# A two-layer recurrent block on one core: key rotation, key turning, query spreading and the joint of two attentions rearranged

### What does this kernel compute?

```python
def layer0_latent(x):                      # x: 4 x 256 tokens, 256 wide
    q = rmsnorm(x @ wq_a.T, q_a_ln_w) @ wq_b.T            # 16 heads, 128 + 64
    ckv = x @ wkv_a.T
    kv, k_pe = rmsnorm(ckv[..., :64], kv_a_ln_w), ckv[..., 64:]
    q_pe, k_pe = apply_rope(q_pe, cos, sin), apply_rope(k_pe, cos, sin)
    q_abs = einsum('bhsd,hdc->bhsc', q_nope, q_absorb)
    scores = (q_abs @ kv.T + q_pe @ k_pe.T) * SCALE       # causal, softmax
    return (attn @ kv @ out_absorb) @ wo.T

def layer0_gate(x):
    gating = softmax(x @ W_gate.T)                        # 16 ways, best one kept
    k_shared = einsum('bth,bthd->btd', indicator, k)      # 16 columns a token
    v_shared = einsum('bth,bthd->btd', gating_top1, v)
    return softmax(causal(q @ k_shared.T / 4)) @ v_shared # 16 heads of 16

x = x + layer0_latent(ln(x)) * silu(layer0_gate(ln(x)))
x = x + layer1_recurrence(ln(x)) * silu(layer1_experts(ln(x)))
```

### What was edited?

- The rotation of the keys moves ahead of the wait for the inverse roots and does both halves of a row tile in one instruction; the roots are taken in two instructions, each with its own count, where one took both.
- TensorE makes the projections of keys and values in another order, four ahead of the latent transposes and four behind.
- The gate keys (`krep`) are transposed and copied out ahead of the first attention, where it was after its sixth unit; the two PSUM banks of `AB` change places.
- GpSimd fills `no_keys` and `kz` after the gather, where it was before it, and stages the third query tail there; SyncE's write of zeros, which waits for that fill, is issued at that later point, ahead of the swap of the second head pair.
- The 32 transfers that spread the queries go out in four groups of 8 behind the swaps, where two groups of 16 went ahead of them.
- The barrier is gone from all five engines. The first four units of the second attention are interleaved with the end of the first (`OVER = 4`), and GpSimd makes its first query tiles within the last units.
- The first row tiles of the output projection are computed within the end of the second attention.
- The first block of gathered rows of the mixture is transposed one block earlier.

```diff
@@ -294,7 +294,8 @@
...
         QB = (5, 6)
-        AB = (4, 7)
+        AB = (7, 4)
+        OVER = 4
         NP = NH // 2
@@ -349,7 +350,7 @@
...
         downs_in = lambda m: () if m < 2 or m == LASTB + 2 else (LASTB - 1, LASTB) if m == LASTB + 1 else (m - 2,)
-        blocks_in = lambda m: (0, 1) if m == A0 - 1 else (m + 2 - A0,) if A0 <= m < A0 + NBLK - 2 else ()
+        blocks_in = lambda m: (m + 2 - A0,) if A0 - 2 <= m < A0 + NBLK - 2 else ()
         tile_of = lambda m: m if m < A0 else m - NBLK
@@ -362,9 +363,9 @@
...
             load = lambda s, dst, src: eng.dma_start(dst, src).then_inc(sem(s), 16)
+            load("s_ident", ident[:, :], a["c_ident"])
             for h in range(4):
                 load(f"s_x{h}", x_res[:, 2 * h:2 * h + 2, :], x_v[:, 2 * h:2 * h + 2, :])
-            load("s_ident", ident[:, :], a["c_ident"])
             kview = lambda w: w.rearrange("(k p) c -> p k c", p=P)
@@ -402,9 +403,9 @@
...
-            def spread(a_):
-
-                for j in range(4):
+            def spread(a_, heads):
+
+                for j in heads:
                     for k, part in enumerate((q_hi, q_lo, q_hi, q_lo)):
@@ -416,14 +417,14 @@
...
             for n in range(1, NP):
-                if n == 3:
+                swap(n, 0)
+                swap(n, 1)
+                if n == 2:
                     eng.wait_ge(sem("s_cleared"), 32)
                     eng.wait_ge(sem("s_krep"), 1)
-                if 3 <= n < 5:
-                    spread(n - 3)
-                swap(n, 0)
-                swap(n, 1)
-            phase_end(eng, 1)
+                if 2 <= n < 6:
+                    spread(n // 2 - 1, (0, 1) if n % 2 == 0 else (2, 3))
+            eng.wait_ge(mla.s_T, UNITS)
             load("s_wz", wz, kview(a["w_z"]))
@@ -510,11 +511,24 @@
...
             tt(gsm, glog, bc(gm), ALU.subtract).then_inc(sem("s_gsub"), 1)
+            pe_v = praw[:, :, QL + KVL:QL + KVL + ROPE].rearrange("p (b h) c -> p b h c", b=NB)
+            kp_v = kc[:, :, KVL:P].rearrange("p (b h) c -> p b h c", b=NB)
+            rt = [RA[:, 4096 + k * 256:4096 + (k + 1) * 256]
+                  .rearrange("p (b h c) -> p b h c", b=NB, h=2) for k in range(4)]
+            co = rope_tok[:, 0:2, :].unsqueeze(1).broadcast_to([P, NB, 2, 32])
+            si = rope_tok[:, 2:4, :].unsqueeze(1).broadcast_to([P, NB, 2, 32])
             link(tt(oneh, glog, bc(gm), ALU.is_equal))
...
             tell(tt(oneh, io, bc(small[:, 7, :]), ALU.is_equal), "s_onehot")
+            a1, a2 = pe_v[:, :, :, 0:32], pe_v[:, :, :, 32:64]
+            tt(rt[0], a1, co, ALU.mult)
+            tt(rt[1], a2, si, ALU.mult)
+            tt(rt[2], a2, co, ALU.mult)
+            link(tt(rt[3], a1, si, ALU.mult))
+            tt(kp_v[:, :, :, 0:32], rt[0], rt[1], ALU.subtract)
+            tt(kp_v[:, :, :, 32:64], rt[2], rt[3], ALU.add)
@@ -533,25 +547,11 @@
...
             tt(qs[:, :, QL:], praw[:, :, P:QL], rq.unsqueeze(2).broadcast_to([P, NT, QL2]), ALU.mult).then_inc(sem("s_qs"), 1)
+            dve.wait_ge(sem("s_rms"), 2)
             link(tt(kc[:, :, 0:KVL], praw[:, :, QL:QL + KVL], rk.unsqueeze(2).broadcast_to([P, NT, KVL]), ALU.mult))
...
-            pe_v = praw[:, :, QL + KVL:QL + KVL + ROPE].rearrange("p (b h) c -> p b h c", b=NB)
-            nc.vector.tensor_copy(kc[:, :, P:P + KVL], kc[:, :, 0:KVL])
-            kp_v = kc[:, :, KVL:P].rearrange("p (b h) c -> p b h c", b=NB)
-            rt = [RA[:, 4096 + k * 256:4096 + (k + 1) * 256]
-                  .rearrange("p (b h c) -> p b h c", b=NB, h=2) for k in range(4)]
-            for h in range(2):
-                co = rope_tok[:, h, :].unsqueeze(1).broadcast_to([P, NB, 32])
-                si = rope_tok[:, 2 + h, :].unsqueeze(1).broadcast_to([P, NB, 32])
-                a1, a2 = pe_v[:, :, h, 0:32], pe_v[:, :, h, 32:64]
-                tt(rt[0][:, :, h, :], a1, co, ALU.mult)
-                tt(rt[1][:, :, h, :], a2, si, ALU.mult)
-                tt(rt[2][:, :, h, :], a2, co, ALU.mult)
-                link(tt(rt[3][:, :, h, :], a1, si, ALU.mult))
-                tt(kp_v[:, :, h, 0:32], rt[0][:, :, h, :], rt[1][:, :, h, :], ALU.subtract)
-                last = tt(kp_v[:, :, h, 32:64], rt[2][:, :, h, :], rt[3][:, :, h, :], ALU.add)
-            tell(last, "s_kc")
+            tell(nc.vector.tensor_copy(kc[:, :, P:P + KVL], kc[:, :, 0:KVL]), "s_kc")
@@ -610,19 +610,21 @@
...
-            for u in range(UNITS + 3):
+            for u in range(UNITS + OVER):
                 i, l = u // mla.U, u % mla.U
...
                     dve_max(dve, mla, i, l, i == 0)
+                else:
+                    dve_max(dve, gat, 0, u - UNITS, True)
                 if 1 <= u <= UNITS:
                     dve_recip(dve, u - 1, (u - 1) % mla.U)
-                if u >= 3:
+                if 3 <= u < UNITS + 3:
                     dve_turned(dve, mla, u - 3, (u - 3) % mla.U, (u - 7) // 2 + 1 if u >= 7 else None)
-                if u in (2, 3):
-                    sine(1, u - 2)
+                if u in (1, 2):
+                    sine(1, u - 1)
+                if u == 3:
+                    rotated_a(1)
                 if u == 4:
-                    rotated_a(1)
-                if u == 5:
                     rotated_b(1)
@@ -632,7 +634,6 @@
...
                     rotated_b(i + 1)
-            phase_end(dve, 1)
@@ -649,7 +650,8 @@
...
                     u = i * gat.U + l
-                    dve_max(dve, gat, i, l, first)
+                    if not first or l >= OVER:
+                        dve_max(dve, gat, i, l, first)
                     if not (first and l < 3) and l % 4 != 2:
@@ -882,7 +884,8 @@
...
             pool.wait_ge(sem("s_ms"), 1)
-            root(small[:, 4:6, :].rearrange("p a t -> p (a t)"), small[:, 0:2, :].rearrange("p a t -> p (a t)"), 2 * NT, "s_rms")
+            root(small[:, 4, :], small[:, 0, :], NT, "s_rms")
+            root(small[:, 5, :], small[:, 1, :], NT, "s_rms")
@@ -899,10 +902,6 @@
...
-            pool.wait_ge(sem("s_wprep_sb"), 4)
-            nc.gpsimd.memset(no_keys, 0.0).then_inc(sem("s_kz"), 1)
-            pool.wait_ge(sem("s_kz"), 1)
-            nc.gpsimd.tensor_copy(kz, no_keys.unsqueeze(1).broadcast_to([P, 2, TOK])).then_inc(sem("s_kz"), 1)
             pool.wait_ge(sem("s_onehot"), 1)
@@ -911,48 +910,49 @@
...
                     pool.wait_ge(sem("s_late"), LATE)
+                    pool.wait_ge(sem("s_wprep_sb"), 4)
                     stage(0)
...
             cosine(0, 1)
+            stage(2)
+            nc.gpsimd.memset(no_keys, 0.0).then_inc(sem("s_kz"), 1)
+            pool.wait_ge(sem("s_kz"), 1)
+            nc.gpsimd.tensor_copy(kz, no_keys.unsqueeze(1).broadcast_to([P, 2, TOK])).then_inc(sem("s_kz"), 1)
...
+            def heads_in(i, b, at):
+                v = slice(b * S, (b + 1) * S)
+                for w in range(2):
+                    last = nc.gpsimd.tensor_copy(QS[:, w, v], at(QT[w], i, v))
+                last.then_inc(sem("s_slot"), 1)
+            first_heads = lambda b: heads_in(0, b, lambda q, i, v: q[:, i, v])
+
             for u in range(UNITS):
...
                 pool_scale(pool, u, l)
-                if u == 0:
-                    stage(2)
-                if u in (1, 2):
-                    cosine(1, u - 1)
+                if u in (0, 1):
+                    cosine(1, u)
                 if l == 4 and i + 3 < NP:
...
                     cosine(i + 1, 1)
+                if UNITS - 5 <= u < UNITS - 1:
+                    if u == UNITS - 5:
+                        pool.wait_ge(mla.s_S, UNITS - mla.U)
+                        pool.wait_ge(sem("s_spread"), 16 * 2 * NH)
+                    first_heads(u - UNITS + 5)
                 if u in (19, 27):
...
                     keys_in((u - 19) // 8)
-            pool.wait_ge(mla.s_S, 64)
-            pool.wait_ge(sem("s_spread"), 16 * 2 * NH)
-
-            def heads_in(i, b, at):
-                v = slice(b * S, (b + 1) * S)
-                for w in range(2):
-                    last = nc.gpsimd.tensor_copy(QS[:, w, v], at(QT[w], i, v))
-                last.then_inc(sem("s_slot"), 1)
-            first_heads = lambda b: heads_in(0, b, lambda q, i, v: q[:, i, v])
-            first_heads(0)
-            phase_end(pool, 1)
-            for b in range(1, NB):
-                first_heads(b)
-
             with pool.Fori(1, 4) as i:
@@ -1083,19 +1083,22 @@
...
                     copy_abs(0, j, h)
+            for k in range(2):
+                act.wait_ge(sem("s_kshTT"), k + 1)
+                A(kshT[:, 512 * k:512 * k + 512], ps[:, AB[k], :], ACT.Copy).then_inc(sem("s_xbank_read"), 1)
             copy_raw(1, 0, False)
             copy_raw(1, 1, False)
-            for u in range(UNITS + 6):
+            for u in range(UNITS + OVER):
                 i, l = u // mla.U, u % mla.U
+                if u >= UNITS + 2:
+                    copy_out(u - UNITS + 28)
                 if u < UNITS:
```

(88 more changed lines are left out.)

### Where does the old version spend its time?

One profiled execution on the slowest core, in us unless ns is written; L12 is line 12 of the kernel. 1 busy time (PEld: TensorE's weight loads), 2 busy tenths in 40 slices (PEclk: granted clock), 3 DMA queues, 4 the chain that ended last, 5 costly groups with the idle time before them and its releaser, 6 DMA issues.

```text
span 497.3 us, 8329 instructions
## 1 busy us (share of the span) xinstructions
PE 453.3 (91%) x2408; PEld 301.7 (61%) x2408; DVE 317.7 (64%) x1087; ACT 260.7 (52%) x669; POOL 199.1 (40%) x278
## 2 busy tenths in 40 slices
PE   4997997998899999989989989999979999999992
PEld 2754555665567667656666668854546566666562
DVE  5279987468377777869999925447452366423477
ACT  2633226556377676759788840146962267344122
POOL 2089209557467767651111001007801364221230
PEclk9998899899979999999999999999989999999998
DMA  8990270788701101010000049394200011110022
GB/s 274 212 261 0 56 188 0 117 119 107 124 4 43 44 9 35 3 44 2 3 0 0 2 158 388 131 355 152 86 22 21 22 42 44 47 39 21 23 90 100
DMA packets 35784, 42.15 MB, mean 85 GB/s; under 512 B 10176, under 2 KB 29760, under 8 KB 35232
## 3 DMA queue, kind: packets, MB, share of 16 engines
q1 hardware_dynamic: 34640, 38.64, 30.0%
q0 software_dynamic: 1104, 3.02, 1.7%
HBM read 27.22 MB, written 6.04 MB: 67 GB/s over the span
## 4 chain that ended last, share of the span: by engine, by line
PE 57%; DVE 14%; ACT 10%; SPq 9%; issue 6%; POOL 3%; DMA 1%; DVEq 0%; ACTq 0%; POOLq 0%
PE ps L1554 13%; PE ps L1568 7%; SPq L411 6%; PE ps L1483 6%; PE ps L1248 4%; PE ps L1320 3%; PE ps L233 3%; PE ps L226 3%; PE ps L1365 3%; PE ps L1466 3%; ACT R L279 3%; SPq L401 3%; PE ps L225 2%; PE ps L1261 2%; DVE EXP L255 2%
## 5 line engine op out<-in xcount | busy, mean ns | idle before, releaser
L269 POOL TENSOR_SCALAR MB<-MB,ri 128x128 f32<-128x128 f32 (+1 forms) x128 | 68.5, 549 | 46.4 <-DVE ri L261 45.8
L279 ACT ACTIVATE MB<-MB,mx 128x128 f32<-128x128 f32 (+1 forms) x128 | 57.1, 447 | 55.3 <-DVE mx L246 55.0
L246 DVE CUSTOM_DVE_ANT_0 MB<-ps,tables 128x128 f32<-128x128 f32 (+1 forms) x128 | 40.4, 353 | 30.2 <-PE ps L226 29.9
L1554 PE MATMUL ps<-EXP,rope_feat 128*128 x120 | 54.2, 594 | 0.2 <-issue 0.2
L279 ACT ACTIVATE R<-R,mx 128x128 f32<-128x128 f32 (+1 forms) x128 | 48.7, 445 | 9.9 <-DVE mx L246 9.7
L731 DVE TENSOR_TENSOR MB<-MB,ps 128x512 f32<-128x512 f32 x23 | 15.8, 686 | 57.1 <-ACT MB L1228 28.2
L1228 ACT ACTIVATE MB<-ps 128x512 f32<-128x512 f32 x23 | 13.7, 598 | 61.4 <-PE ps L1554 61.3
L255 DVE COPY EXP<-ps 128x384 f32<-128x384 f32 x80 | 43.8, 548 | 2.0 <-PE ps L233 2.0
L246 DVE CUSTOM_DVE_ANT_0 R<-ps,tables 128x128 f32<-128x128 f32 (+1 forms) x128 | 39.1, 354 | 4.1 <-PE ps L226 2.7
L878 POOL TENSOR_TENSOR rstd<-ve,half_neg 128x2 f32<-128x2 f32 x12 | 9.2, 771 | 78.2 <-DVE ve L488 78.2
L1320 PE MATMUL ps<-EXP,y 128*128 128x512 f32 x64 | 35.7, 640 | 4.3 <-DVE q_tail L562 1.8
(11 more groups left out here) (252 smaller groups left out, 1042.8 us busy)
## 6 DMA issues: line engine op xcount, KB each, us to landing
EXP<-in_w_gu SPq DMA_DIRECT2D x8, 1024.0 KB, 11.1
R<-R SPq DMA_DIRECT2D x64, 64.0 KB, 2.0
EXP<-in_w_dn SPq DMA_DIRECT2D x8, 512.0 KB, 11.7
EXP<-in_w_nope SPq DMA_DIRECT2D x1, 2048.0 KB, 10.4
EXP<-in_w_o SPq DMA_DIRECT2D x1, 2048.0 KB, 14.5
EXP<-xn SPq DMA_DIRECT2D x16, 128.0 KB, 4.6
EXP<-EXP SPq DMA_DIRECT2D x16, 128.0 KB, 4.7
MB<-sorted_rows SPq DMA_DIRECT2D x15, 128.5 KB, 2.0
```

The source lines that it names most:

```text
L246: last = nc.vector.tensor_tensor_reduce(out=c.scr[l % c.scr_depth][:, lo:hi], in0=ps[:, c.banks[l % c.depth], lo:hi], in1=mask[:, lo:hi], ...
L269: last = nc.gpsimd.tensor_scalar(v[:, lo:hi], v[:, lo:hi], ri[:, at, k + q:k + q + 1], 1.0, ALU.mult, ALU.mult)
L279: last = nc.scalar.activation(c.prob[l % c.prob_depth][:, lo:hi], c.scr[l % c.scr_depth][:, lo:hi], ACT.Exp, bias=c.least(l, q), scale=-1. ...
L1554: last = mm_(ps[:, bank, :], rows(k), weight(m, k * 2 * FF + w * FF, FF), start=(k == 0), stop=(k == 1))
```

### What were the times without the change?

| | |
|---|---|
| time, median of 3 runs | 496.67 us (495.32 to 498.12) |
| the profiled execution, its own time | 499.41 us |
| its span in the profile | 497.3 us |
| mean granted clock of TensorE | 0.976 |
| TensorE (PE) busy | 453.3 us, 91% |
| VectorE (DVE) busy | 317.7 us, 64% |
| ScalarE (ACT) busy | 260.7 us, 52% |
| GpSimd (POOL) busy | 199.1 us, 40% |

### Faster or slower?

The edit saved 3.3% of the run time.

The changed kernel takes 480.6 us (480.09 to 481.47) against 496.85 us before: ratio 0.9665, 95% interval 0.9625 to 0.9705, so 16.3 us less. The span of the profiled execution is 479.4 us against 497.3 us; that is 17.9 us and not 16.3, as the profiled execution of the kernel before (499.41 us) was itself 2.6 us above its median and that of the changed kernel (481.47 us) 0.9 us.

A forecast was written before the change was run, and what follows sets the result against it. TensorE, busy for 91% of the span, was taken to bound the kernel nearly everywhere, so gains come only from closed gaps and the reduced clock behind them. Terms summed to 19 us, less 1.5 us: 479 us, range 472 to 488 us.

The forecast's parts named there:

- the rotation: First stage: with the rotation ahead of the root, TensorE's waits of 1.91 and 1.82 us should vanish: 5 us.
- the gate keys: First attention: the 3.41 us wait for the copied gate keys goes, with a few microseconds at half clock: 5 us.
- the order on the queue: First attention: spreads thinned to 8 with 8 swaps per head pair end the 2.42 us wait and clock loss: 5 us.
- the mixture: Mixture: turning the first block's gathered rows earlier gives half a microsecond at most.
- my later doubt: Before the gate-key run: first-stage wait and half clock offset the loop's gain; putting keys back stays within 1.5 us of 480.6.
- The joint and the output projection: Barrier between attentions, TensorE idle 2.6 us of 10: 2.5 us; second attention's end, idle filled by projection work: 1.5 us.
- The deduction of 1.5 us: Taken off the sum for gaps coming back elsewhere, as the write of zeros stands right ahead of the second pair's swap.

### Why the total was right though several of its steps were not

**The total.** Forecast were 479 us in a range of 472 to 488 us; 480.6 us were measured, the ratio being 0.9665 (0.9625 to 0.9705). That the total came within 2 us is in good part luck. The forecast had the direction and the kinds of gap right, but its terms were off by up to 5 us each, and the errors cancelled: too much by 5 us for the rotation and by 2 us for the gate keys, too little by 3 us for the order on the queue and by 1.5 us for the mixture, and 1.5 us taken off for a risk that cost nothing.

**The main cause.** Half of the gain is the order on SyncE's queue. With the 32 transfers that spread the second attention's queries alone put back into two groups of 16 ahead of the swaps, the kernel took 490.06 us, ratio 0.9832 (0.9803 to 0.9861), 8.3 us more, good to some 2.5 us. A transfer of 128 KB took the queue 0.5 to 1.4 us to hand out, so 16 of them held a pair's swap for some 16 us, of the 17.7 us that a head pair takes; the swap of the fourth head pair went out at 105.92 us instead of 101.84 us and that of the fifth at 128.03 us instead of 119.52 us. VectorE then waited 6.03 and 4.20 us for the swapped rows in its rotation, and TensorE 2.61 and 0.77 us for VectorE. The forecast priced this at 5 us, from the single longest wait (2.42 us) and the clock of 0.81 in its stretch, which by themselves are 5.8 us. The step that was mis-sized is that price: the late swaps also made shorter waits in the neighbouring stretches. With the groups put back TensorE idled 6.6 us over 88 to 160 us against 1.9 us, and the clock took 3.4 us more. One wait is not the price of a late producer; the idle time and the clock of the whole affected stretch are.

**The first stage.** The forecast gave 5 us to the rotation's new place, by adding up the waits of 1.91 and 1.82 us on TensorE and the half clock behind them. Both waits did vanish, and the first queries came 3.8 us earlier, but the first attention's loop of units started only 0.6 us earlier (2.8 us in other traces with the same first stage, and as much with the rotation put back). With the rotation alone put back behind the roots the kernel took 479.96 us, ratio 0.9658 (0.9616 to 0.9699): the place is worth nothing that these runs can show. The step that failed is the inference from TensorE's waits to the end of the stage. That end hangs on VectorE, which waits for the end of GpSimd's gather of the gate keys and then works almost without a gap through their reduction, copies, rotations and the splitting of the gate queries: 21.5 us from 48.07 to 69.54 us with the rotation behind the roots, 23.0 us from 48.78 to 71.73 us in the changed kernel, 21.6 us from 50.80 to 72.35 us before. With the rotation ahead, VectorE waited 7.80 us for that gather, with the rotation behind 0.88 us, so the move only emptied time beside the gather. TensorE's gain turned into a wait of 2.61 us for the gate keys. Moreover the rotation then stood ahead of the instruction that feeds the root: this one started at 28.15 us (26.79 to 27.79 us in three other traces with the same first stage), against 26.24 us with the rotation behind.

What the first stage did give was not in the forecast. The reduction started 2.0 us earlier than before (2.7 us with the rotation put back), as GpSimd's fill of `no_keys` and `kz`, 3.5 us long, no longer stood ahead of the gather. That this move is the cause is read from the traces; no run took it alone.

**The gate keys.** Forecast were 5 us for taking their turning (transposing and copying out) out of the first attention. With it put back there the kernel took 484.14 us, ratio 0.9724 (0.9674 to 0.9774), 2.9 us more, which by itself is hardly clear of noise. With the rotation put back in both kernels it was 482.12 us against 479.96 us, 2.2 us, and the loop itself took 1.9 us longer in the one pair of traces and 2.6 us in the other. The direction was right. The forecast's term was too large, and so was my later doubt that the new wait in the first stage eats the gain: that wait lies beside VectorE's work. The size of 2.9 us is loose, as the executions of that kernel lie 5.6 us apart; one of them, the profiled, also ran at a clock of 0.87 from 345 to 358 us, behind a wait of 2.84 us for the mixture's gathered rows.

**The joint and the output projection.** Forecast were 2.5 and 1.5 us. With the barrier and the separate ends put back the kernel took 482.44 us, 0.8 us more by the ratios and 2.1 us by the traces (42.20 us against 40.09 to 40.15 us across the joint). The stretch from the first heads of the second attention to the mixture, which holds the output projection, gave 1.5 us in the traces; no run took it alone.

**The mixture.** At most half a microsecond was forecast for turning the first block's rows earlier. With this alone put back the kernel took 482.21 us, ratio 0.9705 (0.9663 to 0.9747), 2.0 us more, and each of its executions (481.67 to 483.65 us) took longer than each of the changed kernel's (480.09 to 481.47 us). What was left out is the clock. TensorE waited 2.49 us before (2.79 us with the part put back) for ScalarE's copy and then ran at a mean of 0.89 (0.88) over about 15 us. The changed kernel waits 2.01 us for the gathered rows instead and keeps 1.00. The wait hardly shrank; what followed it did. The new order does not always keep the clock: four other traces with it waited 0.89 to 1.35 us and took 27.8 to 27.9 us from the first shared to the first expert's gate projection (28.4 us in the changed kernel, 30.9 us before), but the one with the wait of 2.84 us fell to 0.87 and took 30.3 us.

**The deduction of 1.5 us.** It rested on the write of zeros now standing ahead of the second pair's swap. It stood there before as well: SyncE issued it at 59.95 us then and at 59.02 us now. The write did wait for the later fill, which ended at 58.99 us, but the second pair's swap followed only at 66.52 us (65.82 us before), so the wait held nothing up.

**Sum.** By ratios the parts give 8.3 + 2.9 + 2.0 + 0.8 - 0.3 us, and the traces 1.5 us for the projection: 15.2 us of 16.6 (0.0335 of 496.85 us). Each difference of ratios is good to some 2.3 to 3.2 us, so by the ratios only the first is clear of noise, and the sum leaves room for the earlier gather, which no run priced.

### What carries over to other kernels?

- When several queues of work feed a loop, follow the engine whose first instruction in the loop comes last, here VectorE, back to its last real wait. Waits of the busiest engine ahead of that point can all vanish without moving the loop.
- On a queue that one sequencer feeds in order, put the small transfers that somebody waits for ahead of the bulk that nobody needs yet, and give out the bulk in portions that fit one turn of the loop.
- Price a wait of TensorE with the granted clock of the stretch behind it. Two waits of about the same length can differ by 1.5 us in what they cost.

### What did the runs show of the hardware?

**The same wait, with and without a drop of the clock.** Ahead of the transposes of the gate keys TensorE waited 2.61 us in the changed kernel, and the transposes behind ran at 1.2 GHz (8 in 1.97 us, granted clock 0.50 from 58.2 to 60 us). In the kernel that has only the mixture's first gathered rows turned later, as before, and so the same code up to there, the wait was 2.48 us and the clock stayed at 2.4 GHz (granted clock 1.00 from 56.7 to 59 us):

```profile
56.70 1.09 PE L1251 MATMUL ps<-ident,EXP 128*128 128x128 f32 x8 [2.48 <-DVE EXP L595]
```

From these transposes to the loop's first scores TensorE took 10.4 us there (56.70 to 67.14 us) and 12.0 us in the changed kernel (58.19 to 70.19 us). The first masked extreme came at 69.52 us against 71.73 us; of these 2.2 us, 1.2 us had been there at the start of VectorE's reduction (47.55 against 48.78 us), and 1.0 us came behind it. The Trainium skill, "TensorE: Matmul & The Clock Gate", Part 1, says that the clock follows the engine's recent activity by a free-running measure and so varies from run to run. These two traces agree with that as far as they go; that it makes part of the spread of single executions is an inference.

**VectorE beside GpSimd.** The two halves of the rotation are the same instructions. Before, with GpSimd at its gather and at the staging of weights in between, neighbours of one shape took 0.28 or 0.81 us; ahead of the root, with GpSimd idle, twice the columns took 0.42 us. Timelines of VectorE, before and after:

```profile
41.84 0.28 DVE L548 TENSOR_TENSOR EXP<-R,tables 128x128 f32<-128x128 f32 x1
42.04 0.81 DVE L549 TENSOR_TENSOR EXP<-R,tables 128x128 f32<-128x128 f32 x1
```

```profile
25.15 0.42 DVE L527 TENSOR_TENSOR EXP<-R,tables 128x256 f32<-128x256 f32 x1
```

VectorE's copies of the gate keys show the same. In the changed kernel two of them took 0.36 us with GpSimd idle and the next two 1.62 us, beside GpSimd's product with the cosine. Timelines of VectorE and of GpSimd:

```profile
54.89 0.36 DVE L595 COPY EXP<-MB 128x128 f32<-128x128 f32 x2
...
55.57 1.62 DVE L595 COPY EXP<-MB 128x128 f32<-128x128 f32 x2
```

```profile
55.51 1.26 POOL L903 TENSOR_TENSOR R<-R,rope_feat 128x512 f32<-128x512 f32 x1 [1.02 <-DMA R<-R]
```

The Trainium skill, "GPSIMD Engine Reference", Specifications, says that the two engines share their SBUF interfaces, with contention for VectorE instructions that have two SBUF inputs or run in a two-port mode. The traces agree, for the products with two SBUF inputs: 0.28 against 0.81 us.
